# Two small operands of VectorE's edge work move from SBUF to PSUM, and its operations change order

### Which function is being tuned?

```python
h = act(edge_scalars @ Wfc1)           # silu in layer 0, relu in layer 1
w = h @ Wfc2                           # 192 weights for each edge
w0, w1, w2, w3 = w[:, :64], w[:, 64:128], w[:, 128:160], w[:, 160:192]
e0, e1 = f0[edge_src], f1[edge_src]    # gathered rows: 64 scalars, 32 vectors of 3
sh0, sh1 = edge_attr_sh[:, :1], edge_attr_sh[:, 1:4]
mid0 = w0 * e0 * sh0
mid1 = w3 * jnp.einsum('eum,em->eu', e1, sh1) / jnp.sqrt(3.0)
mid2 = w1[:, :, None] * e0[:, :, None] * sh1[:, None, :]
mid3 = w2[:, :, None] * e1 * sh0[:, :, None]
n0 = jax.ops.segment_sum(mid0, edge_dst, num_segments=n)   # and so on for mid1 to mid3
...
x = layernorm(x + layer(x, ...))
```

### What does the change do?

Two regions are set aside in each of the two PSUM banks of the window sums: one for the column numbers 0 to 23, which are copied there once, ahead of the loops, and one for the 16 harmonics of a chunk and edge, which VectorE copies there from SBUF behind the one-hot of every chunk. The one-hot, the spread and the product of harmonics and rows read these copies. The spread now comes ahead of the wait for the rows. The sum of the components comes between the two halves of the products, and the part of the products that needs that sum comes at the end, for both halves.

```diff
+SPH_AT = COUNT_COLS + WIN
+IOTA_AT = SPH_AT + TILES * SPH
...
+        sph_ps = [ps[:, SPH_AT:IOTA_AT].rearrange("p (t m) -> p t m", t=TILES) for ps in win_ps]
+        iota_ps = [ps[:, IOTA_AT:IOTA_AT + WIN] for ps in win_ps]
...
+            dve.wait_ge(pair_act, pairs_by(1, n_quads))
+            for h in range(2):
+                own(nc.vector.tensor_copy(iota_ps[h], iota[:, :]))
...
-            def spread_hot(h, b, i):
+            def spread_hot(h, harmonics):
...
-                    sph[:, b, i, :, :].unsqueeze(3).broadcast_to([P, TILES, SPH, WIN]), ALU.mult)
-
-            def sh_times(h, slot, b, i):
+                    harmonics.unsqueeze(3).broadcast_to([P, TILES, SPH, WIN]), ALU.mult)
+
+            def sh_times(h, slot, harmonics):
...
-                    sph[:, b, i, :, 1:SPH].unsqueeze(3).broadcast_to([P, TILES, VEC, MUL1]), ALU.mult)
+                    harmonics[:, :, 1:SPH].unsqueeze(3).broadcast_to([P, TILES, VEC, MUL1]), ALU.mult)
...
             def windows(l, c, k):
...
-                    hot[:, h, :, SPH, :], iota[:, :].unsqueeze(1).broadcast_to([P, TILES, WIN]),
+                    hot[:, h, :, SPH, :], iota_ps[h].unsqueeze(1).broadcast_to([P, TILES, WIN]),
...
+                dve.wait_ge(sph_in[b], group_loads(l, c, k))
+                nc.vector.tensor_copy(sph_ps[h], sph[:, b, k % BODY, :, :]).then_inc(sph_copied, 1)
 
             def spreads(l, c, k):
-                g, h, slot, b, i = chunk_no(l, c), half(l, k), ring(l, k), group_buf(l, k), k % BODY
+                g, h, slot = chunk_no(l, c), half(l, k), ring(l, k)
+                dve.wait_ge(hot_made, g + 1)
+                dve.wait_ge(sph_copied, g + 1)
+                spread_hot(h, sph_ps[h]).then_inc(hot_ready, 1)
                 dve.wait_ge(rows_in[slot], rows_landed(l, c, k))
                 if k == FAR_AT:
                     dve.wait_ge(far_copied, (c - FAR_AT) + (16 * n_far * l + 16))
-                dve.wait_ge(sph_in[b], group_loads(l, c, k))
-                sh_times(h, slot, b, i).then_inc(vec_made, 1)
-                dve.wait_ge(hot_made, g + 1)
-                spread_hot(h, b, i).then_inc(hot_ready, 1)
-                dve.wait_ge(vec_made, g + 1)
-                sh_sum(h).then_inc(dot_made, 1)
+                sh_times(h, slot, sph_ps[h]).then_inc(vec_made, 1)
...
-            def products(l, c, k, q):
-                g = chunk_no(l, c)
-                if q == 0:
-                    dve.wait_ge(dot_made, g + 1)
-                dve.wait_ge(w_ready, 2 * g + q + 1)
-                multiply(half(l, k), ring(l, k), q).then_inc(prod_done, 1)
+            def products(l, c, k):
+                g, h, slot = chunk_no(l, c), half(l, k), ring(l, k)
+                dve.wait_ge(w_ready, 2 * g + 1)
+                multiply(h, slot, 0)
+                dve.wait_ge(vec_made, g + 1)
+                sh_sum(h).then_inc(dot_made, 1)
+                dve.wait_ge(w_ready, 2 * g + 2)
+                multiply(h, slot, 1)
+                dve.wait_ge(dot_made, g + 1)
+                multiply_dot(h, 0).then_inc(prod_done, 1)
+                multiply_dot(h, 1).then_inc(prod_done, 1)
```

More of the change, by code:

```diff
@@ L187, in build @@
         hot_made, hot_ready = sem("hot_made"), sem("hot_ready")
-        vec_made, dot_made = sem("vec_made"), sem("dot_made")
+        vec_made, dot_made, sph_copied = sem("vec_made"), sem("dot_made"), sem("sph_copied")
         summed, acc_added = sem("summed"), sem("acc_added")
@@ L911, in windows @@
                 g, h, at = chunk_no(l, c), half(l, k), held(dve, c * TILES)
+                b = group_buf(l, k)
                 if reached(g, 2):
@@ L944, in multiply, with multiply_dot @@
                     row[:, :, MUL0:FEAT].rearrange("p t (m u) -> p t m u", m=VEC), ALU.mult)
-                return nc.vector.tensor_tensor(out[:, :, D_AT:PROD], w[:, :, C_AT + MUL1:WNUM],
+            def multiply_dot(h, q):
+                w = w_ps[2 * h + q][:, 0:2 * WNUM].rearrange("p (t n) -> p t n", t=2)
+                return nc.vector.tensor_tensor(prod[:, h, 2 * q:2 * q + 2, D_AT:PROD], w[:, :, C_AT + MUL1:WNUM],
                                                sh_dot[:, h, 2 * q:2 * q + 2, :], ALU.mult)
-            def products(l, c, k, q):
-                g = chunk_no(l, c)
-                if q == 0:
-                    dve.wait_ge(dot_made, g + 1)
-                dve.wait_ge(w_ready, 2 * g + q + 1)
-                multiply(half(l, k), ring(l, k), q).then_inc(prod_done, 1)
+            def products(l, c, k):
[9 more added lines that the diff above has]
+                multiply_dot(h, 1).then_inc(prod_done, 1)
             def add_window(l, h, nodes):
@@ L1114, in step @@
                         spreads(l, c, k)
-                        products(l, c, k, 0)
-                        products(l, c, k, 1)
+                        products(l, c, k)
                 over_steps(dve, step, base[NT - 1] + (RESID if l == 0 else NORM))
@@ L1135, in general @@
                         dve.wait_ge(gen_rows, 16 * TILES * (g + 1))
-                        sh_times(0, 0, 0, 0).then_inc(gen_step, 1)
+                        sh_times(0, 0, sph[:, 0, 0, :, :]).then_inc(gen_step, 1)
                         dve.wait_ge(gen_step, steps_before + 1)
@@ L1143, in general @@
                         multiply(0, 0, 0)
-                        multiply(0, 0, 1).then_inc(gen_prod, 1)
+                        multiply(0, 0, 1)
+                        multiply_dot(0, 0)
+                        multiply_dot(0, 1).then_inc(gen_prod, 1)
                         def window(v, number):
@@ L1156, in window @@
                                                     ALU.add).then_inc(gen_step, 1)
-                            spread_hot(0, 0, 0).then_inc(gen_hot, 1)
+                            spread_hot(0, sph[:, 0, 0, :, :]).then_inc(gen_hot, 1)
                             dve.wait_ge(gen_step, before + 2)
```

### Where does the old version spend its time?

The page is one execution under the profiler, slowest core; times in us unless marked ns, Lnnn a source line. Parts: engine busy times, 40 slices in busy tenths (PEclk is TensorE's granted clock), DMA queues, the critical chain, the costliest instruction groups (busy, mean ns, idle before and its releaser), DMA issues. The chain is left out here.

```text
span 4121.9 us, 111971 instructions
## 1 busy us (share of the span) xinstructions
PE 3649.5 (89%) x24044; PEld 2970.8 (72%) x24044; DVE 3405.3 (83%) x12542; ACT 670.2 (16%) x1322; POOL 3089.9 (75%) x3198
## 2 busy tenths in 40 slices
PE   8889999898999899898978988888888888889888
PEld 6677777776777777677757777777777777777777
DVE  5788888888888888888877888888888888888887
ACT  1011211111121211112111111111111111111111
POOL 6777777777777777777757777777777777777776
PEclk9999999999999999999989999999999999999998
DMA  5333333333333333333323333333333333333332
GB/s 140 79 86 85 84 85 84 86 83 86 85 84 85 83 87 84 85 85 84 87 61 76 79 78 78 78 78 78 77 78 78 77 78 78 78 77 79 78 79 67
DMA packets 468562, 337.49 MB, mean 82 GB/s; under 512 B 286775, under 2 KB 410838, under 8 KB 468098
## 3 DMA queue, kind: packets, MB, share of 16 engines
q0 software_dynamic: 152880, 260.40, 24.6%
q1 hardware_dynamic: 309058, 70.22, 8.5%
q10 hardware_dynamic: 6160, 2.79, 0.3%
HBM read 312.96 MB, written 16.06 MB: 80 GB/s over the span
## 5 line engine op out<-in xcount | busy, mean ns | idle before, releaser
L593 POOL DMA_INDIRECT rows<-table,src x3174 | 3059.1, 964 | 1012.7 <-issue 883.8
L1278 PE MATMUL bank<-hot,prod 128*128 128x96 f32 x6448 | 1406.1, 301 | 394.8 <-DVE acc L965 360.3
L1278 PEld LDWEIGHTS bank<-hot,prod 128*128 128x128 f32 x6448 | 1022.4, 197 | 601.5 <-DVE prod L945 319.8
L1280 PE MATMUL bank<-hot,prod 128*128 128x48 f32 x6448 | 1148.8, 261 | 0.0
L1280 PEld LDWEIGHTS bank<-hot,prod 128*128 128x128 f32 x6448 | 1013.8, 198 | 0.0
L667 ACT ACTIVATE hidden<-bank 128x256 f32<-128x256 f32 (+1 forms) x806 | 395.0, 490 | 3016.9 <-PE bank L1243 2977.4
L1243 PE MATMUL bank<-attr,fc1w 128*128 128x256 f32 (+1 forms) x1612 | 761.1, 556 | 2.9 <-ACT hidden L667 2.5
L937 DVE TENSOR_TENSOR prod<-bank,rows 128x256 f32<-128x256 f32 x1612 | 676.7, 420 | 104.4 <-PE bank L1260 3.2
L1260 PEld LDWEIGHTS bank<-fc2w,hidden 100*128 100x128 f32 x3224 | 573.6, 198 | 219.8 <-issue 203.1
L900 DVE TENSOR_TENSOR sh_vec<-rows,sph 128x384 f32<-128x384 f32 x806 | 449.7, 558 | 314.1 <-DMA rows<-table,src 307.0
L1256 PE MATMUL bank<-fc2w,hidden 128*128 128x384 f32 x1612 | 626.4, 514 | 0.0
(11 more groups left out here) (109 smaller groups left out, 1560.8 us busy)
## 6 DMA issues: line engine op xcount, KB each, us to landing
far<-table SPq DMA_DIRECT2D x4000, 0.6 KB
rows<-table,src POOLq DMA_INDIRECT x3174
far<-table ACTq DMA_DIRECT2D x2400, 0.6 KB
attr<-in_attr SPq DMA_DIRECT2D x201, 64.0 KB
attr<-in_attr SPq DMA_DIRECT2D x201, 40.0 KB
sph<-in_sph SPq DMA_DIRECT2D x100, 64.0 KB
x_in_t<-in_xt SPq DMA_DIRECT2D x49, 96.0 KB
rows<-far SPq DMA_DIRECT2D x50, 80.0 KB
```

Source lines behind the costliest of these rows:

```text
L593: return nc.gpsimd.indirect_dma_start(out=rows[:, slot, t, :], out_offset=None, in_=d[f"table{l}"][0:NT * P, :], in_offset=bass.IndirectOf ...
L1278: mm(ps[:, 0:AB_COLS], p[:, 0:C_AT], o[:, 0:SPH, :].rearrange("p b w -> p (b w)"), start=(t == 0), stop=last, skip_group_check=True)
L1280: done = mm(ps[:, AB_COLS:COUNT_COLS], p[:, C_AT:PROD], o[:, 0:SPH + 1:SPH, :], start=False, stop=last, skip_group_check=True)
```

### How long did it take before?

| what | before |
|---|---|
| time, median of 3 runs | 4126.93 us (4125.57 to 4129.03) |
| the profiled execution: its time, its span | 4123.75 us, 4121.9 us |
| TensorE busy | 3649.5 us (89%), 24044 matmuls |
| VectorE busy | 3405.3 us (83%), 12542 instructions |
| GpSimd busy | 3089.9 us (75%), of it 3174 gathers 3059.1 us, mean 964 ns |
| ScalarE busy | 670.2 us (16%) |
| VectorE, harmonics times rows (L900) | x806, 449.7 us, mean 558 ns |
| VectorE, spread of the one-hot (L894) | x806, 444.5 us, mean 551 ns |
| VectorE, sum of the components (L905) | x806, 472.5 us, mean 586 ns |
| VectorE, one-hot (L915) | x806, 208.5 us, mean 259 ns |

### What happened to the run time?

Run time stayed within half a per cent, down by 0.43%.

The changed kernel takes 4110.83 us, the median of 17 runs (4091.22 to 4132.27), against 4129.03 us (4124.42 to 4132.66) for the kernel before beside it. The ratio is 0.9957, with a 95% interval of 0.9942 to 0.9972: 0.4% faster, about 18 us, a third of what was forecast. The scatter is new: 41 us in place of 8 us.

A forecast was written before the change was run, and what follows sets the result against it. GpSimd's row gathers were taken to set the pace in both edge loops. From 4127 us, minus 57 (gathers), minus 1 (drains), plus 6 (first layer's give-back), came 4075 us, range 4066 to 4102.

The forecast's parts named there:

- GpSimd set the pace: In the two edge loops GpSimd issues 3174 row gathers one behind another, 1.25 us each with its gap.
- two SBUF inputs lengthened the gathers: Gathers starting during a VectorE multiplication with both inputs in SBUF last longer: mean 964 ns against a median of 946 ns.
- the 57 us of the forecast: Excess gather time over both edge loops, 3174 x 18 ns; nearly all of it goes if PSUM operands free GpSimd.
- VectorE would just keep up in the first layer: First layer: VectorE should just keep up with gathers of 4.92 us per chunk and give a few us back.
- 0.3 us for the copy and its wait: Added to VectorE per chunk: a short copy and the spread's wait for it, about 0.3 us.
- 0.14 us for the wait of the products for the sum: VectorE's wait that goes away: 27.5 us over 399 products, or 0.14 us per chunk.
- a net 0.16 us or less: VectorE's net addition per chunk, 0.16 us or less since node work hides part of it.
- 0.21 us per chunk: VectorE's wait for rows, 42.1 us per 200 chunks, held to be about the net addition.
- the first layer would give back only a few us of the gain (6 us in the sum): First layer, VectorE just keeping up with the gathers: a few us given back, entered as + 6 us.
- the ends of the layers shorten by under 1 us: Drains at the end of both layers shorten by under 1 us each, as the spread leaves the chain.
- The strongest way to the other side: PSUM operand frees nothing; copy makes VectorE first layer's limit: 0.1 us x 403 chunks more, about 4165 us; slower: chance 0.05.

### Why was the prediction half right?

The main cause of what was measured: the change frees GpSimd of all the time that VectorE's two-input multiplications had cost its gathers, 57 us, but only the second layer turns that into time (21.7 us). In the first layer VectorE's step grew by 0.36 us, and the layer passed from GpSimd's pace to that of VectorE and, through it, TensorE. With half of VectorE's sum of the components left out (0.22 us of a step), all else equal, the kernel took 4069.9 us; as changed it takes 4110.8 us. Of these 41 us some 21 are VectorE's own pace, which the fastest execution (4091.2 us) pays too, and some 20 go with stretches in which TensorE's granted clock is at its lower level, which now lengthen the layer.

- **That GpSimd set the pace, and that two SBUF inputs lengthened the gathers: right.** The mean gather fell from 964 to 946 ns, its busy time by 57.3 us against the 57 us of the forecast, and a gather that starts inside a multiplication now lasts 0.95 us where 1.27 us was seen; before, 285 of the 355 that started inside the spread of the one-hot or the product of harmonics and rows took 0.96 us or more, and now 1 of 539. With the same new order but the operands left in SBUF the mean was 973 ns and the time 4174.6 us, so it is the place of the operands that does it, not the order. The second layer's gathers went from 2005.4 to 1983.7 us, and to 1983.7 to 1984.6 us in every run with the operands in PSUM. The Trainium skill, page "SBUF — State Buffer", section "Who interferes with whom", says that a VectorE instruction with two SBUF inputs contends with a GpSimd instruction that reads SBUF, and that one with at most one SBUF input, outside its two-port modes, does not; the trace agrees, with 1.27 and 0.95 us. The same section infers that a multiplication with two SBUF inputs leaves the making of a DMA's descriptors alone; for these gathers, which read their row numbers from SBUF, the 57.3 us say otherwise.
- **That VectorE would just keep up in the first layer: wrong, and this is the step that failed.** The forecast took 0.3 us for the copy and its wait, less 0.14 us for the wait of the products for the sum: a net 0.16 us or less, against 0.21 us per chunk in which VectorE had waited for rows. The copy was sized rightly (0.28 us), and the move of the sum to between the products gave back more than was reckoned (0.22 us). What the forecast left out: with the two small products at the end, behind a wait of their own, they and the window additions behind them take 1.39 us where they took 1.07 us, 0.32 us more; why they do isn't shown. So the net addition was 0.36 us, in a step that went from 4.11 to 4.47 us. The 0.21 us were also read at the old pace: 57 us over 806 chunks, 0.07 us each, leave about 0.14 us of them once GpSimd is freed. The step is under the 4.92 us of a chunk at GpSimd's pace, but node work and a stop at the end of each loop round come on top: a round of 16 chunks took 79.5 us even at the higher mean clock of 0.96, where its 63 gathers need 63 x 1.25 = 78.8 us. VectorE's waits for rows are zero from 1000 to 2000 us.
- **That the first layer would give back only a few us of the gain (6 us in the sum): wrong, as it follows from that step.** The layer could have gone from 2046.1 to 2013.5 us, which is what it took with half of VectorE's sum left out. It took 2035.5 us in the fastest execution of the changed kernel and 2059.0 us in an ordinary one, so 22 to 46 us were given back. Part of that is VectorE's own pace: with TensorE's small counting products left out, the kernel took 4090.8 us, within 4 us from run to run, and the first layer 2037.7 us. From there to the 4069.9 us with the shorter sum are 21 us.
- **TensorE was not in the forecast at all.** After a wait of TensorE for VectorE (1.83 us for a norm, or 4.86 us at the end of a loop round in the kernel without the copy) its granted clock can fall to half for some us; in one such place four products of the same kind take 2.77 us at half clock and 1.46 us behind it, and VectorE has to wait for TensorE, there 0.75 and 1.00 us. Before the change a loop round took 79.9 to 80.5 us whether the granted clock was 0.92 or 0.98; now it takes 79.1 to 80.0 us at 0.96 and 81.7 to 82.9 us at 0.90 to 0.94. The fastest execution had one such long round in 20, an ordinary one 12, and over 20 rounds that is 24.9 us, as much as the two executions differ by (23.4 us). That adds about 19 us to the median, by the run without TensorE's counting products (ratio 0.9912 against 0.9957). It also explains the scatter of 41 us, as far as two traces and the mean granted clocks of the 17 executions (0.949 in the fastest, 0.934 in the slowest) show it; the scatter shrinks to 4 us without the counting products and to 2 us with the shorter sum. What decides how many rounds fall to the lower clock stays open.
- **That the ends of the layers shorten by under 1 us: right for the last, not for the first.** From the last gather to the end it was 19.5 us and is 18.6 us. Behind the first layer GpSimd's wait grew from 26.3 to 37.2 us, which fits a ring of four buffers that lets it run ahead of a VectorE that is late.

The strongest way to the other side was named as the copy making VectorE the limit of the first layer. The limit came, but beside a GpSimd that was freed, so that the kernel still gained. That the copy alone is to blame isn't shown: without it the kernel took 4117.1 us, as VectorE then waited for the one-hot in its place (0.29 us where 0.45 us was spent), stopped longer at the end of each round (4.6 us) and waited 45 us for TensorE in the first layer.

### What carries over to other kernels?

When an engine that sets the pace is freed, the gain ends where the next engine begins: work out for each stage how much time that engine has to spare after the change, with its waits, its node work and its stops at loop ends, and not only what the freed one saves. Time to spare that was read at the old pace shrinks by what the freed engine saves (here from 0.21 to about 0.14 us per chunk). A step that is reordered must be counted from start to start along its whole length; a wait that goes at one place (0.22 us) came back at another (0.32 us). And an engine that loses its last time to spare also begins to pay for every slow stretch of its neighbours, which shows as scatter from run to run.

### What did the runs show of the hardware that was not expected?

- One wait between two dependent VectorE operations can cost more than the operation (0.17 us): the copy of 16 elements was followed by the spread after 0.27 us, but by an operation that doesn't need it after 0.08 us (1513.00 to 1513.08). The Trainium skill, page "VectorE: DVE Perf Modes", section "The DRAIN you can't avoid", reports eight copies that took the same time with a semaphore after each as with one after the last; here the operation that waits starts 0.19 us later than the one that doesn't, and between the product of harmonics and rows and the sum that needs it the wait took 0.11 us (0.58 for 0.47 us).
- VectorE's stop at the end of a loop round was 2.6 to 2.9 us before, 3.1 to 3.6 us after, and about 4.6 us in two parts in both kernels without the copy. With the sum put back ahead of the products it was 2.6 to 2.9 us again. Why it depends on the program wasn't tried.
- The new order with operands in SBUF lengthened the gathers more than the old one (973 against 964 ns) and made the kernel 1.2% slower, though nothing was added to it: more gathers started inside an operation with two SBUF inputs (481 against 355 in the two multiplications), and the stop at loop ends grew.
